# Output turns in four parts between the layer-norm turns, fewer dummy matmuls, and a later maximum in a convolution-attention-expert kernel

**Trace summary.** One profiled execution on the slowest core, in us unless ns is written; L12 is line 12 of the kernel. 1 busy time (PEld: TensorE's weight loads), 2 busy tenths in 40 slices (PEclk: granted clock), 3 DMA queues, 4 the chain that ended last, 5 costly groups with the idle time before them and its releaser, 6 DMA issues. The chain is left out here.

```text
span 367.0 us, 6375 instructions; the slowest of 8 cores (361.8 to 367.0 us)
## 1 busy us (share of the span) xinstructions
PE 332.6 (91%) x2368; PEld 243.8 (66%) x2368; DVE 254.0 (69%) x598; ACT 182.0 (50%) x320; POOL 101.0 (28%) x121
## 2 busy tenths in 40 slices
PE   0996989999999999999999999999999968898994
PEld 0585979899978988877856655655544865485322
DVE  3999968979788679588688789888321498481023
ACT  2646446345345445454555665665797149322001
POOL 6000043669593462322302111102010157100000
PEclk9998799999999999999999999999999999699998
DMA  7810010300000001001000049449400499169702
GB/s 140 256 44 18 18 24 15 91 0 2 3 1 30 0 2 29 2 2 30 0 30 0 2 132 283 188 121 300 180 2 1 118 300 363 62 237 291 276 2 114
DMA packets 8030, 34.02 MB, mean 93 GB/s; under 512 B 1344, under 2 KB 1984, under 8 KB 4800
## 3 DMA queue, kind: packets, MB, share of 16 engines
q1 hardware_dynamic: 8000, 33.62, 29.0%
HBM read 32.57 MB, written 1.05 MB: 92 GB/s over the span
## 5 line engine op out<-in xcount | busy, mean ns | idle before, releaser
L1492 DVE TENSOR_REDUCE mpart<-ps 128x1 f32<-128x512 f32 (+2 forms) x144 | 87.1, 639 | 20.9 <-PE ps L846 18.6
L1218 ACT ACTIVATE ex<-ps 128x512 f32<-128x512 f32 (+1 forms) x136 | 74.2, 586 | 53.4 <-PE ps L868 42.7
L775 PE MATMUL ps<-cp,w2s 128*128 128x256 f32 (+1 forms) x576 | 92.8, 298 | 4.5 <-DVE w2s L1340 2.3
L775 PEld LDWEIGHTS ps<-cp,w2s 128*128 128x128 f32 x576 | 81.2, 195 | 16.8 <-issue 7.8
L846 PE MATMUL ps<-kst,qst 128*128 128x512 f32 (+2 forms) x144 | 55.3, 403 | 0.4 <-DVE qm L1515 0.2
L868 PE MATMUL ps<-qm,kst 128*128 128x512 f32 (+2 forms) x144 | 51.9, 394 | 0.8 <-DVE qm L1515 0.3
L898 PE MATMUL ps<-ex,vs 128*17 128x512 f32 (+2 forms) x288 | 38.2, 562 | 0.2 <-ACT ex L1218 0.2
L775 PE MATMUL ps<-xp,w1s 128*128 128x256 f32 (+1 forms) x252 | 34.7, 288 | 2.4 <-DVE xp L1425 2.4
L846 PEld LDWEIGHTS ps<-kst,qst 128*128 128x128 f32 x144 | 26.5, 189 | 14.2 <-ACT ex L1218 5.3
L775 PEld LDWEIGHTS ps<-xp,w1s 128*128 128x128 f32 x252 | 31.9, 189 | 4.1 <-DVE xp L1425 2.8
L868 PEld LDWEIGHTS ps<-qm,kst 128*128 128x128 f32 x144 | 25.9, 188 | 12.6 <-ACT ex L1218 6.9
(11 more groups left out here) (206 smaller groups left out, 532.9 us busy)
## 6 DMA issues: line engine op xcount, KB each, us to landing
wa<-in_f SPq DMA_DIRECT2D x11, 1024.0 KB, 13.5
late<-in_f SPq DMA_DIRECT2D x6, 1024.0 KB, 14.8
xn<-in_x_nat SPq DMA_DIRECT2D x8, 256.0 KB, 3.4
zt<-in_f SPq DMA_DIRECT2D x2, 1024.0 KB, 7.1
T<-in_f SPq DMA_DIRECT2D x2, 1024.0 KB, 6.2
z<-in_f SPq DMA_DIRECT2D x2, 1024.0 KB, 9.7
xi<-in_x_cm SPq DMA_DIRECT2D x6, 320.0 KB, 3.1
T<-in_w SPq DMA_DIRECT2D x1, 1152.0 KB, 10.4
```

What stands on the lines that cost most here:

```text
L775: mm = pe.matmul(acc[:, a, dst, :], w[:, wi, dy, form, lo:lo + C], x[:, xi_, src, form, :], start=(m == wi == xi_ == 0), stop=(m >= HALF - ...
L1218: act.activation(ex[:, n % ESL, 0:w], ring(("exp", g, u))[:, 0:w], ACT.Exp).then_inc(e_out.sem, 1)
L1492: dve.tensor_reduce(mpart[:, g % 2, r, c:c + 1], ring(st)[:, 0:w], AX.X, ALU.max).then_inc(smax.sem, 1)
```

**Timings so far.**

| | us |
|---|---|
| timed runs | 367.34 and 374.81, median 371.07 |
| profiled execution | 368.93 |
| its span, slowest core (core 1) | 367.0 |
| spans of the other cores | 361.8 to 365.3 |
| TensorE busy in the span | 332.6 (91%) |
| VectorE busy | 254.0 (69%) |
| ScalarE busy | 182.0 (50%) |
| GpSimd busy | 101.0 (28%) |
| granted TensorE clock of core 1, 305 to 310 | 1.00 |
| the same, 310 to 315 | 0.86 |
| the same, 315 to 320 | 0.50 |
| the same, 320 to 325 | 0.96 |

**Computes.**

```python
# layer 0: two 3x3 convolutions, a gate, causal attention with DK=4, DV=16; x: (4, 64, 64, 128)
c2 = conv_same(conv_same(elu(x), W1, b1), W2, b2)
a, b = jnp.split(c2, 2, axis=-1)
c3 = a * sigmoid(b)
...
x = x + c3 + multihead @ W3 + b3
# layer 1: attention without softmax, then 64 experts that each choose 8 tokens
t = x.reshape(4, 4096, 128)
n = _ln_t(t)
t = t + einsum('bts,bsd->btd', einsum('btd,bsd->bts', n, n), n)
z = _ln_t(t)
probs = softmax(z @ gate_w.T + gate_b, axis=1)          # over the 4096 tokens
topv, topi = top 8 tokens of each expert
pooled = sum over the 8 of topv * z[topi]               # one row for each expert
out = gelu([pooled, 1] @ weight1) , then [., 1] @ weight2
t = t + scatter_add(out * topv at topi)
```

**Patch.** The output turns become `turn_out(0)` to `turn_out(3)`, of 16 matmuls each. Part 0 stands ahead of `turn_z2(6)`, part 1 behind `turn_z2(7)` and ahead of the last logits, parts 2 and 3 where all four stood. Each waits for the sums of T that it needs. To have a bank free early, the banks of `lin` are rotated (`lin_bank`): the first three avoid the one that the last turn of `zt` fills, so `lin` starts without waiting for that copy (only `lin(3)` does). The transfers behind the output turns wait for all four parts. The dummies behind the bias matmul are 12, not 15. GpSimd normalises no tile of groups 6 and 7; VectorE takes two of group 6. The maximum over the two halves, which the exponential needs, is taken behind the comparisons of the ranking, not ahead of them.

```diff
-WARM_START, WARM_Z, WARM_LIN, WARM, WARM_OUT = 6, 24, 7, 15, 5
-DVE_TILES = (0, 0, 0, 0, 0, 0, 1, 2)
+WARM_START, WARM_Z, WARM_LIN, WARM, WARM_OUT = 6, 24, 7, 12, 5
+DVE_TILES = (0, 0, 0, 0, 0, 0, 2, 2)
...
+        def lin_bank(n):
+            return ps[:, (bank_of[("zt", GROUPS - 1)] + 1 + n) % LS, :]
...
-            return POOL_TILES[n % 2]
+            return POOL_TILES[n % 2] if n < GROUPS - 2 else 0
...
-            sp.wait_ge(t1_ps, 1)
+            sp.wait_ge(t1_ps, 4)
             load_w2(1)
             load_w2(2)
...
             pe.wait_ge(gram_out.sem, gram_out.at(GROUPS - 1))
-            pe.wait_ge(zt_out.sem, zt_out.at(GROUPS - 1))
+            pe.wait_ge(zt_out.sem, zt_out.at(GROUPS - 2))
             pe.wait_ge(t_out.sem, t_out.at(GROUPS - 1))
 
             def lin(n):
+                if n == LS - 1:
+                    pe.wait_ge(zt_out.sem, zt_out.at(GROUPS - 1))
...
+            def turn_out(n):
+                pe.wait_ge(t1_out.sem, t1_out.at(max(n + LS, 2 * n + 1)))
+                for t in range(4 * n, 4 * n + 4):
+                    for h in range(2):
+                        rows = out_rows(n, h)
+                        mm = pe.matmul(lin_bank(n)[rows, 128 * (t % 4):128 * (t % 4) + 128],
+                                       T[:, TOK // 256 * h + t, 0:CH], ident,
+                                       start=(t % 4 == 0), stop=False, skip_group_check=True)
+                mm.then_inc(t1_ps, 1)
+
             for n in range(LS):
                 lin(n)
             stay_warm(WARM_LIN)
             for n in range(GROUPS):
+                if n == GROUPS - 2:
+                    turn_out(0)
                 turn_z2(n)
+                if n == GROUPS - 1:
+                    turn_out(1)
                 if n + LS < GROUPS:
                     lin(n + LS)
                 if n and n % 2 == 0:
                     logits(n // 2 - 1)
             logits(PAIRS - 1)
-            for t in range(TOK // 256):
-                n = t // 4
-                for h in range(2):
-                    rows = out_rows(n, h)
-                    mm = pe.matmul(ps[rows, n, 128 * (t % 4):128 * (t % 4) + 128], T[:, TOK // 256 * h + t, 0:CH], ident,
-                                   start=(t % 4 == 0), stop=False, skip_group_check=True)
-            mm.then_inc(t1_ps, 1)
+            turn_out(2)
+            turn_out(3)
...
-            act.wait_ge(tkd, 4)
+            act.wait_ge(s_most, 2)
             act.activation(probs[:, 0:HT], p[:, 0:HT], ACT.Exp, bias=tk[:, 2, 1:2],
...
-            dve.tensor_tensor(most[:, 0:1], own[:, 0:1], other[:, 0:1], ALU.max).then_inc(tkd, 1)
-            dve.wait_ge(tkd, 3)
-            dve.tensor_scalar(most[:, 1:2], most[:, 0:1], -1.0, None, ALU.mult).then_inc(tkd, 1)
-
             for h, before in enumerate((ALU.is_gt, ALU.is_ge)):
...
             ins.then_inc(tkd, 1)
-            dve.wait_ge(tkd, 5)
+            dve.tensor_tensor(most[:, 0:1], own[:, 0:1], other[:, 0:1], ALU.max).then_inc(s_most, 1)
+            dve.wait_ge(tkd, 3)
             dve.tensor_reduce(rank, cmp[:, :, :], AX.X, ALU.add).then_inc(tkd, 1)
-            dve.wait_ge(tkd, 6)
+            dve.wait_ge(s_most, 1)
+            dve.tensor_scalar(most[:, 1:2], most[:, 0:1], -1.0, None, ALU.mult).then_inc(s_most, 1)
+            dve.wait_ge(tkd, 4)
```

More of the change, by code:

```diff
@@ L580, in program @@
         logit_ps, logit_out, top_out = (signal(n) for n in ("logit_products", "logits_out", "pair_top8"))
-        tkd, tke, tot, p_out, s_big, t1_ps = (semaphore(n) for n in (
-            "topk_steps", "topk_exp", "denominators", "p_out", "big_columns", "t1_products"))
+        tkd, s_most, tke, tot, p_out, s_big, t1_ps = (semaphore(n) for n in (
+            "topk_steps", "topk_most", "topk_exp", "denominators", "p_out", "big_columns", "t1_products"))
         pt_out = [semaphore("p_copied_act"), semaphore("p_copied_dve")]
@@ L969, in lin @@
                     tile = NT * ORDER[n] + r
-                    mm = pe.matmul(ps[:, n % LS, 128 * r:128 * r + 128], zt[:, 128 * tile:128 * tile + 128], G[:, :],
+                    mm = pe.matmul(lin_bank(n)[:, 128 * r:128 * r + 128], zt[:, 128 * tile:128 * tile + 128], G[:, :],
                                    start=True, stop=True)
@@ L1104, in _ @@
                     rows = slice(E * h, E * h + E)
-                    mm = pe.matmul(ps[out_rows(n, h), n, :], oo[rows, :], p[rows, GT * n:GT * n + GT], start=False,
+                    mm = pe.matmul(lin_bank(n)[out_rows(n, h), :], oo[rows, :], p[rows, GT * n:GT * n + GT], start=False,
                                    stop=True, skip_group_check=True)
@@ L1317, in _ @@
                 act.wait_ge(fin, 2 * (n + 1))
-                act.activation(res[:, GT * n:GT * n + GT], ps[:, n, :], ACT.Copy).then_inc(res_act, 1)
+                act.activation(res[:, GT * n:GT * n + GT], lin_bank(n), ACT.Copy).then_inc(res_act, 1)
         @block.vector
@@ L1607, in sum_t1 @@
                 dve.wait_ge(lin_ps.sem, lin_ps.at(n))
-                dve.tensor_tensor(T[:, here, :].rearrange("p t c -> p (t c)"), ps[:, n % LS, :],
+                dve.tensor_tensor(T[:, here, :].rearrange("p t c -> p (t c)"), lin_bank(n),
                                   T[:, here, :].rearrange("p t c -> p (t c)"), ALU.add).then_inc(t1_out.sem, 1)
@@ L1707, in _ @@
             ins.then_inc(tkd, 1)
-            dve.wait_ge(tkd, 5)
+            dve.tensor_tensor(most[:, 0:1], own[:, 0:1], other[:, 0:1], ALU.max).then_inc(s_most, 1)
+            dve.wait_ge(tkd, 3)
             dve.tensor_reduce(rank, cmp[:, :, :], AX.X, ALU.add).then_inc(tkd, 1)
-            dve.wait_ge(tkd, 6)
+            dve.wait_ge(s_most, 1)
+            dve.tensor_scalar(most[:, 1:2], most[:, 0:1], -1.0, None, ALU.mult).then_inc(s_most, 1)
+            dve.wait_ge(tkd, 4)
             dve.wait_ge(s_fb, 64)
             dve.tensor_tensor(place, rank, xc[:, X_RANK:X_RANK + 8], ALU.add).then_inc(tkd, 1)
-            dve.wait_ge(tkd, 7)
+            dve.wait_ge(tkd, 5)
             dve.scalar_tensor_tensor(out=kept, in0=place, scalar=8.5, in1=own, op0=ALU.is_lt, op1=ALU.mult)
             dve.tensor_scalar(none, place, 8.5, BIG, ALU.is_gt, ALU.mult).then_inc(tkd, 1)
-            dve.wait_ge(tkd, 8)
+            dve.wait_ge(tkd, 6)
             dve.tensor_tensor(taken, kept, none, ALU.add).then_inc(tkd, 1)
-            dve.wait_ge(tkd, 9)
+            dve.wait_ge(tkd, 7)
             dve.wait_ge(s_big, 1)
@@ L1722, in _ @@
             dve.match_replace(left[:, :], taken, p[:, :], GONE).then_inc(tkd, 1)
-            dve.wait_ge(tkd, 10)
+            dve.wait_ge(tkd, 8)
             dve.wait_ge(tke, 1)
@@ L1744, in _ @@
             dve.tensor_copy(sums[E:2 * E, 1:2], sums[0:E, 0:1]).then_inc(tkd, 1)
+            dve.wait_ge(tkd, 9)
+            dve.tensor_tensor(sums[:, 2:3], sums[:, 0:1], sums[:, 1:2], ALU.add).then_inc(tkd, 1)
+            dve.wait_ge(tkd, 10)
+            dve.reciprocal(sums[:, 3:4], sums[:, 2:3]).then_inc(tkd, 1)
             dve.wait_ge(tkd, 11)
[L1746 to L1749, removed]
             dve.tensor_scalar(foldr[:, :], xc[:, X_FOLD:X_FOLD + E], sums[:, 3:4], None, ALU.mult).then_inc(tot, 1)
@@ L1785, in _ @@
                 dve.wait_ge(fin, 2 * (n + 1))
-                dve.tensor_copy(res[:, GT * n:GT * n + GT], ps[:, n, :]).then_inc(res_dve, 1)
+                dve.tensor_copy(res[:, GT * n:GT * n + GT], lin_bank(n)).then_inc(res_dve, 1)
         @block.gpsimd
```

**Outcome.** The kernel now needs 0.65% less time.

The changed kernel took 364.98 us in the median of 21 runs. Of the 20 runs of the kernel before, 13 lie at 373 to 375.5 us, a length at which later traces show some cores at a granted clock of 0.81 from about 295 us to the end, so the comparison goes by the other seven, at 366.7 to 367.7 us, and not by the median of all, 373.28 us. The ratio is 0.9935, with a 95% interval of 0.9906 to 0.9964: a small gain, 2.4 us (1.3 to 3.5) on 367.3 us. The profiled execution took 363.13 us; its slowest core spans 361.2 us, the others 360.1 to 360.9.

A forecast was written before the change was run, and what follows sets the result against it. Between 291 and 328 us a chain through all engines, TensorE's order included, was taken to set the end. Gains of 0.6, 1.0, 1.5 and 0.25 sum to 3.4 us; from 367.3 to 368.9, predicted 364.5 us, range 361.5 to 368.5.

The forecast's parts named there:

- Start of `lin`: At about 292 us: without the wait for ScalarE's copy, `lin` starts at about 291.75, not 292.47; 0.6 us earlier.
- The clock: Around the last logits, 0.50 from 315 to 320: output turns filling the wait ahead of `turn_z2(6)` keep it up; 1.0 us.
- the tile taken from GpSimd: GpSimd's normalised tile of group 6: about 0.2 us more at best.
- The queue: TensorE ahead of the first probabilities' turn, ready 326.1, begun 327.60: two parts and three dummies less save 1.5 us.
- The maximum: Moved out of VectorE's chain, ahead of the first probabilities: another 0.25 us.
- The way to no gain: Clock falls anyway, part 1 takes 2.2 us, fewer dummies slow the expert matmuls (14 us at full clock); about 369 us.

**Why the prediction was right in direction and too large in size.**

The forecast was 364.5 us, from 367.3 to 368.9 before: a gain of at least 2.8 us, with a sum of 3.4. The time, 364.98 us, is in the range given, but the gain was 2.4 us (ratio 0.9935, interval 1.3 to 3.5 us), of which 1.5 us is found on a core that keeps its clock, as most do. The time came closer to the forecast than the terms did.

**The main cause of the measured gain** is two waits taken out of one chain, each paid on every core. TensorE starts `lin`, the products of the turned layer-norm result with the gram matrix, without ScalarE's last copy: 0.84 us (0.79 us of idle time became none; with that wait alone put back the 0.79 us returned and every later distance stayed). And the turn of the first probabilities stands 8.18 us behind the last logits, where it stood 9.01: 0.83 us. About 0.2 us is lost behind, which leaves 1.5. In a second comparison, on another chip, the whole gain was 1.5 us (ratio 0.9959). The 0.9 us between 1.5 and 2.4 lie inside the interval; the slowest of eight cores no longer losing its clock at the logits may be in them, but no run measures that share.

**Start of `lin`.** Forecast 0.6 us, measured 0.84. The mechanism was right. By the forecast's own times, 292.47 and about 291.75, the term was 0.7; and `lin` now starts just ahead of the modelled end of the turns, not behind it.

**The clock, the first step that failed.** The forecast took 1.0 us off every execution's end, because the profiled core spent its last logits at a granted clock of 0.50. Only two of eight cores of that trace did. On the others the logits took 1.08 us before and after, and from the first `lin` to the last logits nothing changed (23.38 and 23.41 us): the second of the four parts of the output turns runs while VectorE copies, and the tile taken from GpSimd, put at 0.2 us at best, brought nothing that can be seen in this distance. So the term is 0 on most cores, and 2.7 us on a core that does lose its clock (24.42 and 10.71 us where a full clock takes 23.39 and 9.00).

That filling the wait keeps the clock up is borne out. The clock fell behind two idle stretches of TensorE, 0.38 and 1.17 us, ahead of the turns of groups 5 and 6. In the traces with work in the second of them none of 40 cores fell, in those without it 6 of 24; counted by the mean clock of cores in all runs in which it can be read, it is 1 of 198 with that work and 10 of 64 without. With the output turns alone put back behind the logits one traced core fell again; with five dummies alone put into that wait of the kernel before no core did, neither the eight traced ones, all at 0.81, nor, by the mean clock, the 12 at full clock in its other runs. This agrees with the Trainium skill, TensorE: Matmul & The Clock Gate, section "What's actually happening", which says that the default state is throttled and that activity releases the throttle.

**Why that loss, removed, did not show in full.** The metric is the slowest of eight cores, and the slowest had several reasons to be slow. In the profiled run before, core 1 ended at 367.0 and core 7 at 361.8: of the 5.2 us, 2.46 were there before `lin` started (core 1 got its first weights 2.45 us later, at 9.66 and not 7.21 us), and only 2.7 were the clock. The change leaves the first part. And it made a new reason: with fewer dummies and two parts of the turns gone, TensorE is idle for 1.43 us ahead of the probabilities, and in a second trace of the changed kernel one core of eight fell to 0.50 right behind that and lost 1.56 us.

**The queue, the second step that failed, by its size.** Forecast 1.5 us, measured 0.64. TensorE was indeed late for the first probabilities, but the size was read off the core with the fallen clock, where the turn came 1.5 us behind its data. At full clock the probabilities were ready at about 321.7 and their turn began at 322.4, 0.7 us late. The difference is the output turns at the lower clock, 4.54 us where a full clock takes 3.69; the clock term had already counted the slow turns as saved, so these 0.85 us stand in both terms. The three dummies alone remove the lateness (9.01 became 8.37 us with nothing else changed). The two moved parts, 2.2 us of work by the forecast, added nearly nothing, since once TensorE is early, more earliness is idle time: with the turns put back behind the logits and everything else kept, the distance was 8.33 us, so the moving itself is worth 0.15.

**The maximum.** Forecast 0.25 us, measured 0.19 (8.37 to 8.18): VectorE starts on the probabilities 7.44 us behind the last logits, where it was 7.63.

**The way to no gain** that was named, a clock that falls again because of fewer dummies, is real. It is cheaper than it was painted, 1.56 us on the one core traced with it, in the pooling and not in the expert matmuls. But it is not rare: 22 of 168 cores in the runs of the changed kernel have the mean clock that such a fall would give, about one in each execution, and they end 1.7 us later than the others on average.

**What to carry to other kernels.**

Before a term is read off the slowest core of a profile, look at the same rows on a core with an undisturbed clock: a queue that seems 1.5 us too long may be 0.7, and a matmul that seems worth shortening may only be running at half clock. Two terms read off such a core can hold the same microseconds. When the metric is a maximum over cores, removing one cause of lateness gains only down to the next, so list the causes of the slowest core one by one. Where TensorE waits ahead of work that is on the chain, filling the wait kept the clock up here, with work that has to be done anyway and with dummies alike. Where dummies stand ahead of a wait, too many make TensorE late on every core (0.64 us here), and too few leave an idle time behind which a core may lose its clock; how many are best was not settled.

**What the runs showed of the hardware that was not expected.**

- Cores that ran the same instructions with the same gaps did not agree on the clock: in one execution of the kernel before two of eight fell to 0.50 at the logits, with 0.38 and 1.17 us of idle time ahead of them, and six did not, with the same two waits to 0.01 us. What decides it on a core is not shown.
- The first transfer of weights lets TensorE start between 6.1 and 9.9 us, differently on each core. In the eight traces seven cores of 64 began at 9.2 us or later, and they began `lin` at 291.9 to 293.2 us, the other 57 at 288.8 to 291.7: those 2 to 3 us are still there at the end of a 360 us kernel.
